# Graph network on one core: each step's tile, ring slot and PSUM bank worked out in registers from its block number

## The chip, the cores and the metric

One core of a Trainium2 chip runs the whole program. The metric is the device time of one execution in microseconds (us), the median of three runs. Lower is better. The reader will meet five engines: PE (TensorE, matrix products), DVE (VectorE), ACT (ScalarE), POOL (GpSimd) and SP (SyncE, which issues DMAs). Each engine has a sequencer that takes one instruction after the other: the engine's own work, and also waits and register arithmetic. In the profile a name with a q behind it (PEldq, DVEq, POOLq) is such a sequencer's own instruction.

## The reference, cut to what matters

Four graph layers over 12,500 nodes of 64 features and 212,500 edges. The edges are sorted by target `dst`. Each layer adds to `x` what it computes from `h = relu(layernorm(x))`:

```
L0: support = h @ hamilton; out[src] += edge_weight * support[dst]; x += tanh(batchnorm(out))
L1: rst[dst] += (h * deg_out**-.5 @ W)[src]; x += rst * deg_in**-.5 + bias
L2: agg[dst] += relu(h[src] + edge_attr); x += relu((h + agg) @ W1 + b1) @ W2 + b2
L3: m = batchnorm(relu(batchnorm([h[dst], edge_attr] @ W1a)) @ W1b); seg[src] += m; x += node_model(h, seg / count, u)
```

What matters here are the sums over edges into nodes: one into `src` in L0, one into `dst` in L1, one into `dst` in L2 and one into `src` in L3.

## The kernel before, in words

The edges are cut into 1,661 tiles of 128 (padded to `TP` = 1,664), the nodes into `NB` = 98 blocks of 128. A sum over edges is a walk over (tile, block) pairs. With the edges sorted by the key that they are summed over, each tile touches few neighbouring blocks, and all pairs form one staircase of `KS` = 1,760 steps: step k handles tile t and block b with t + b = k. In each step DVE compares a tile's keys with the numbers of a block's 128 nodes (a one-hot matrix, 128 by 128, four buffers), and PE multiplies it with the tile's rows, which lie in a ring of `RING` = 128 slots in SBUF.

Which pair belongs to a step depends on the data. `plan_edges` works it out once and stores it as integer rows in the SBUF tensor `plans`:

- `m.plan`: three rows (block, tile, slot) for edges in the order of `dst`. They are used by `scatter_by_source` and by `gather_by_tile` for layers 1 and 2.
- `m.plan2`: two rows for edges in the order of `src`, interleaved: (block, tile) and (slot, bank). They are used by `sum_by_source` (layer 0's second half) and by `gather_by_tile` for layer 3. They go through four DMAs of 4-byte elements to DRAM (L284) and two DMAs back (L288).

While an engine walks the staircase, its sequencer loads the numbers of the next steps into registers with one load instruction (line 605 in the helper `run_values`, TENSOR_LOAD in the profile). `group` loads 8 values, for 8 steps of one row. `pairs_of` loads 32 values, two for each of 16 steps. The registers are then turned into addresses by register arithmetic. The program packs neighbouring products, sums and subtractions of registers into one instruction (FUSED_REGOPS in the profile). An operation that stands alone is ALU_OP.

Stages in the order of time:

- `plan_edges`, then layer 0's node product.
- `scatter_by_source`: makes a record for each edge and scatters it into the order of `src` with one indirect DMA a tile (POOL, L841).
- `sum_by_source`: SP streams the records in chunks of `CH` = 16 tiles (L870); it issues a chunk once the steps are through that free its slots, 14 steps ahead of the chunk's first step. POOL copies the indices out (L893, L894) and gives DVE leave in units of 8 steps (`room`, L886). DVE writes the one-hot matrix (L911) after PE is through with step k-4 (L910). PE waits for it (L944 computes the count to wait for, L600 is the wait) and multiplies into one of 8 PSUM banks (L946). A float32 product is two loads of weights and two matmuls. Here both the slot and the bank are addresses from registers.
- `gather_by_tile` for layers 1, 2 and 3: POOL gathers 128 rows a tile with one indirect DMA (L1190), and waits until the slot's last user is through, 30 steps behind. In layers 2 and 3 DVE adds the edge's part (L1063) and ACT applies relu (L1175). DVE writes the one-hot matrix (L1067), PE multiplies (L1121), and DVE adds the product to the block's sum (L1076). In layers 1 and 3 PE also multiplies the tile with itself (L1134, L1144). In layer 3 DVE scales each chunk (L1049). PE's waits are L1115, and the counts for them are computed at L1113.

Each stage is a loop of 13 rounds of 128 steps and ends with 96 steps (a loop of 3 times 32) without new tiles.

Of the kernel before, what the change touches and what calls it, by code (L numbers as in the profile page):

```python
# [12 lines left out]
ENG = mybir.EngineType  # L13

P = 128
# [71 lines left out]
def allocate(nc, ctx):  # L87
# [53 lines left out]
    m.plan2 = plans[0:64, :]  # L141
    m.plan = [plans[64:65, 0:KC * P], plans[64:65, KC * P:2 * KC * P], plans[96:97, 0:KC * P]]
# [83 lines left out]
def plan_edges(nc, m, a):  # L226

    with ExitStack() as ctx:
# [33 lines left out]
        def _(sp):  # L262
# [20 lines left out]
            for r in range(4):  # L283
                sp.dma_start(m.plan2_rows[r // 2, :].rearrange("(c p a) -> a p c", p=P, a=2)[r % 2], rows_i[:, 1, r, :],  # L284
                             allow_slow_non_contiguous=True).then_inc(s["plan2_out"], 16)
            sp.wait_ge(s["plan2_out"], 64)
            for r in range(2):
                sp.dma_start(m.plan2[32 * r:32 * r + 1, :], m.plan2_rows[r, :].rearrange("(a k) -> a k", a=1)).then_inc(s["plan2_in"], 16)  # L288
# [321 lines left out]
def ahead(k, n):  # L610

    return k + 1 + n
# [13 lines left out]

def scatter_by_source(nc, m, a):
# [219 lines left out]
def sum_by_source(nc, m, sums):  # L847
# [8 lines left out]
    with ExitStack() as ctx:  # L856
# [45 lines left out]
        def _(dve):  # L902
# [11 lines left out]
            def beats(base, units, chunk):  # L914
                tiles, blocks = [], []
                for j in range(units):
                    if j % CH == 0:
                        here, there = pairs_of(nc, ENG.DVE, m, 0, base + j, (SPARE - 1, TP - 1))
                        blocks += here
                        tiles += there  # L920
                    if chunk is not None and j % CH == 0:
                        dve.wait_ge(s["unpacked"], chunk + j // CH + 1)
                    if j % 8 == 0:
                        dve.wait_ge(s["room"], base + j + 8)
                    match(base, j, tiles, blocks)
# [9 lines left out]
        def _(pe):  # L935
            pe.sem_inc(s["summed"], SLACK)

            def beats(base, units):
                for j in range(units):
                    if j % CH == 0:  # L940
                        slots, banks = pairs_of(nc, ENG.PE, m, 1, base + j, (RING - 1, BANK_COUNT - 1))
# [4 lines left out]
                    nc.tensor.matmul(m.banks[:, bass.ds(banks[j % CH] * BANK, RW)], m.onehot[:, j % 4, :],  # L946
                                     m.rec_ring[:, bass.ds(slots[j % CH] * REC, RW)],
# [20 lines left out]
def gather_by_tile(nc, m, a, layer):  # L968
# [15 lines left out]
    with ExitStack() as ctx:  # L984
# [6 lines left out]
        targets = m.sorted_src if layer == 3 else m.dst  # L991
# [35 lines left out]
        def _(dve):  # L1027
# [50 lines left out]
            def beats(base, units, i):  # L1078
                tiles, blocks = [], []
                for j in range(units + 2):  # L1080
                    if j < units:
                        if layer == 3 and j % CH == 0:
                            here, there = pairs_of(nc, ENG.DVE, m, 0, base + j, (SPARE - 1, TP - 1))
                            blocks += here
                            tiles += there
                        elif layer != 3 and j % 8 == 0:
                            blocks += group(nc, ENG.DVE, m.plan, 0, base + j, SPARE - 1)
                            tiles += group(nc, ENG.DVE, m.plan, 1, base + j, TP - 1)
# [14 lines left out]
        def _(pe):  # L1103
# [7 lines left out]
            def step(base, j, slot_no):  # L1111
                k = base + j
                pe.wait_ge(s["onehot"], ahead(k, EARLY))  # L1113
# [9 lines left out]
            def beats(i, last=False):  # L1123
                for j in range(RING):
                    c = j // CH
                    if layer == 3 and j % CH == 0:
                        numbers = pairs_of(nc, ENG.PE, m, 1, i * RING + j, (RING - 1, BANK_COUNT - 1))[0]
                    elif layer != 3 and j % 8 == 0:
                        numbers = group(nc, ENG.PE, m.plan, 2, i * RING + j, RING - 1)
# [21 lines left out]
            with pe.Fori(0, LAG // TAIL) as i:  # L1151
                for j in range(TAIL):
                    if layer == 3 and j % CH == 0:
                        numbers = pairs_of(nc, ENG.PE, m, 1, i * TAIL + TP + j, (RING - 1, BANK_COUNT - 1))[0]
                    elif layer != 3 and j % 8 == 0:
                        numbers = group(nc, ENG.PE, m.plan, 2, i * TAIL + TP + j, RING - 1)
# [700 lines left out]
```

## Time and profile before

| | us |
|---|---|
| median of 3 runs | 11087.54 |
| lowest, highest | 11085.03, 11087.65 |
| the profiled execution's own time | 11095.03 |
| its span, first to last instruction | 11093.3 |
| mean granted TensorE clock | 0.521 |

The span is what the trace covers. The own time of that execution is 1.7 us more. All durations of the rows below come from this one execution. The clock is a share of TensorE's full speed.

### The profile page before, as it was taken

How to read it: one execution, taken by the hardware profiler on the slowest of the kernel's cores; microseconds unless marked ns; L12 is line 12 of the kernel's file. 1: busy time of each engine (PE TensorE's matmuls, PEld its weight loads, DVE VectorE, ACT ScalarE, POOL GpSimd, SP SyncE). 2: the span in 40 equal slices, each digit the busy share in tenths (PEclk: the TensorE clock that was granted, in tenths of full speed). 3: DMA queues.
4: the chain of work that ended last, by engine and by line, in shares of the span. 5: the costliest groups of instructions: out<-in, count | busy, mean ns of one | idle time of the engine just before them, and what ended most of it. 6: DMA issues, size and time to landing. Idle time of an engine off the chain costs nothing. (4 is left out here: it accounts for less than half of the span.)

```text
span 11093.3 us, 191807 instructions
## 1 busy us (share of the span) xinstructions
PE 7342.7 (66%) x27426; PEld 5792.6 (52%) x27427; DVE 6036.9 (54%) x25199; ACT 2007.5 (18%) x7994; POOL 6503.5 (59%) x6969
## 2 busy tenths in 40 slices
PE   0655555555577758888888555555656788888886
PEld 0544444444577756666666333333434566666665
DVE  7666666666555554444444555555555355555553
ACT  3233333333100010000000022222221122122221
POOL 0466666666300037777777377777772577777770
PEclk9555555555555555555555555555556555555556
DMA  2222222232233312222222122222220222222220
GB/s 41 74 89 88 86 90 88 85 91 86 91 117 117 117 40 54 54 54 54 54 52 54 36 53 54 54 54 52 54 54 14 64 81 81 78 81 81 80 75 12
DMA packets 398422, 757.34 MB, mean 68 GB/s; under 512 B 205481, under 2 KB 208585, under 8 KB 370508
## 3 DMA queue, kind: packets, MB, share of 16 engines
q1 hardware_dynamic: 183966, 470.72, 14.0%
q0 software_dynamic: 212992, 275.61, 10.6%
q14 instruction: 984, 8.06, 0.2%
q10 hardware_dynamic: 432, 2.16, 0.0%
q8 instruction: 48, 0.79, 0.0%
HBM read 620.49 MB, written 127.51 MB: 67 GB/s over the span
## 5 line engine op out<-in xcount | busy, mean ns | idle before, releaser
L1190 POOL DMA_INDIRECT arena<-node_table,idx x4992 | 4765.2, 955 | 1763.4 <-issue 1103.4
L1121 PE MATMUL banks<-arena,onehot 128*128 x10560 | 3691.1, 463 | 1299.5 <-ACT arena L1175 555.5
L1121 PEld LDWEIGHTS banks<-arena,onehot 128*128 128x128 f32 x10560 | 2639.1, 311 | 2169.2 <-issue 1821.3
L841 POOL DMA_INDIRECT sorted_edges<-arena,idx x1664 | 1612.8, 969 | 1015.3 <-issue 625.4
L1067 DVE TENSOR_SCALAR onehot<-iota_row,block_base,edge_tables 128x128 f32<-128x128 f32 x5280 | 1879.8, 358 | 396.1 <-PE banks L1121 296.7
L1076 DVE TENSOR_TENSOR arena<-arena,banks 128x65 f32 (+2 forms) x5280 | 1283.8, 243 | 1370.3 <-PE banks L1121 1341.6
L1175 ACT ACTIVATE arena<-arena 128x64 f32<-128x64 f32 x3328 | 854.2, 257 | 3370.4 <-DVE arena L1063 3369.2
L786 PE MATMUL banks<-w_pair,arena 128*128 128x128 f32 x1664 | 662.2, 501 | 1182.3 <-ACT arena L821 1181.9
L1063 DVE TENSOR_TENSOR arena<-arena 128x64 f32<-128x64 f32 x3328 | 759.5, 228 | 1125.3 <-DMA arena<-node_table,idx 1041.6
L786 PEld LDWEIGHTS banks<-w_pair,arena 128*128 128x128 f32 x1664 | 417.2, 311 | 1338.6 <-ACT arena L821 1338.0
L1144 PE MATMUL banks<-arena 128*64 128x65 f32 x3322 | 795.4, 343 | 392.7 <-ACT arena L1175 392.7
L946 PE MATMUL banks<-arena,onehot 128*128 x3520 | 779.4, 419 | 274.5 <-DVE onehot L911 274.5
L946 PEld LDWEIGHTS banks<-arena,onehot 128*128 128x128 f32 x3520 | 759.2, 332 | 294.7 <-issue 294.7
L791 PEld LDWEIGHTS banks<-arena,onehot 128*128 128x128 f32 x3520 | 854.9, 331 | 89.4 <-issue 87.6
L791 PE MATMUL banks<-arena,onehot 128*128 x3520 | 849.0, 397 | 78.6 <-DVE onehot L740 78.2
L911 DVE TENSOR_SCALAR onehot<-iota_row,block_base,edge_tables 128x128 f32<-128x128 f32 x1760 | 577.4, 345 | 439.7 <-POOLq L886 219.0
L1134 PE MATMUL banks<-arena 128*64 128x64 f32 x3328 | 791.0, 341 | 20.9 <-issue 12.9
L816 ACT ACTIVATE arena<-arena,edge_tables 128x64 f32<-128x64 f32 x1664 | 488.7, 341 | 1737.2 <-DVE arena L750 1675.9
L1144 PEld LDWEIGHTS banks<-arena 128*64 128x64 f32 x3322 | 481.0, 206 | 600.5 <-ACT arena L1175 425.0
L740 DVE TENSOR_SCALAR onehot<-arena,block_part 128x128 f32 x1760 | 555.6, 316 | 317.4 <-PE banks L791 293.5
L750 DVE TENSOR_TENSOR arena<-arena,banks 128x64 f32 x1760 | 387.5, 220 | 553.8 <-PE banks L791 547.9
L1134 PEld LDWEIGHTS banks<-arena 128*64 128x64 f32 x3328 | 480.4, 205 | 223.6 <-issue 31.9
(263 smaller groups left out, 3529.8 us busy)
## 6 DMA issues: line engine op xcount, KB each, us to landing
arena<-sorted_edges SPq DMA_DIRECT2D x208, 1048.0 KB, 4.9
arena<-in_attr_t SPq DMA_DIRECT2D x208, 512.0 KB, 3.6
arena<-node_table,idx POOLq DMA_INDIRECT x4992, 2.4
arena<-row_keys SPq DMA_DIRECT2D x110, 512.0 KB, 4.8
arena<-in_attr_pairs SPq DMA_DIRECT2D x104, 512.0 KB, 5.7
sorted_edges<-arena,idx POOLq DMA_INDIRECT x1664, 2.3
node_table<-arena SPq DMA_DIRECT2D x3, 3136.0 KB, 8.8
idx<-src_index SPq DMA_DIRECT2D x208, 8.0 KB, 1.7
```

The lines of the kernel that those rows point to most:

```text
L786: nc.tensor.matmul(m.psum[4 + n % 2][:, 0:P], m.pair_ring[c % 2][:, n % 8 * P:(n % 8 + 1) * P], m.w_pair[:, :], start=True, stop=True).the ...
L791: nc.tensor.matmul(m.psum[j % 4][:, 0:D], m.onehot[:, j % 4, :], m.support[:, bass.ds(blocks[j] * D, D)], start=True, stop=True).then_inc( ...
L841: nc.gpsimd.indirect_dma_start(m.sorted, bass.IndirectOffsetOnAxis(ap=m.idx[:, j % (4 * CH):j % (4 * CH) + 1], axis=0), m.out_ring[:, slot ...
L946: nc.tensor.matmul(m.banks[:, bass.ds(banks[j % CH] * BANK, RW)], m.onehot[:, j % 4, :], m.rec_ring[:, bass.ds(slots[j % CH] * REC, RW)], ...
L1063: v.tensor_tensor(slot(j), slot(j), other, ALU.add).then_inc(s["sum"], 1)
L1067: v.tensor_scalar(m.onehot[:, j % 4, :], m.iota_row[:, :], m.block_base[:, bass.ds(blocks[j], 1)], targets[:, bass.ds(tiles[j], 1)], ALU.a ...
L1076: v.tensor_tensor(rows, rows, m.psum[j % 4][:, 0:width], ALU.add).then_inc(s["added"], 1)
L1121: nc.tensor.matmul(to, m.onehot[:, j % 4, :], rows, start=True, stop=True).then_inc(s["summed"], 1)
L1134: done = nc.tensor.matmul(m.psum[GRAM][0:D, 0:D], attr, attr, start=False, stop=False, skip_group_check=True)
L1144: nc.tensor.matmul(m.psum[GRAM][0:D, 0:RW], slot(j)[0:lanes, :], slots[0:lanes, j * RW:(j + 1) * RW], start=False, stop=False, skip_group_ ...
L1175: a_.activation(slot(j), slot(j), ACT.Relu).then_inc(s["message"], 1)
L1190: nc.gpsimd.indirect_dma_start(slot(j), None, m.table, bass.IndirectOffsetOnAxis(ap=m.idx[:, j:j + 1], axis=0)).then_inc(gathered[j % 32], 16)
```

## The change

PE and DVE load only block numbers, 8 at a time, in `sum_by_source` and in the three `gather_by_tile` stages. The rest is register arithmetic: tile = k - block, slot = (k + 1760 - block) & 127, bank = block & 7. `m.plan2`'s second row is replaced by `m.source_plan`, a row of block numbers alone. The interleaved (block, tile) row stays for POOL's `room`. The plan goes out in three DMAs in place of four. `scatter_by_source` is unchanged.

```diff
-            for r in range(4):
-                sp.dma_start(m.plan2_rows[r // 2, :].rearrange("(c p a) -> a p c", p=P, a=2)[r % 2], rows_i[:, 1, r, :],
+            for r in range(2):
+                sp.dma_start(m.plan2_rows[0, :].rearrange("(c p a) -> a p c", p=P, a=2)[r], rows_i[:, 1, r, :],
                              allow_slow_non_contiguous=True).then_inc(s["plan2_out"], 16)
...
+            sp.dma_start(m.plan2_rows[1, 0:KC * P].rearrange("(c p) -> p c", p=P), rows_i[:, 1, 0, :],
+                         allow_slow_non_contiguous=True).then_inc(s["plan2_out"], 16)
...
+            sp.dma_start(m.source_plan[0], m.plan2_rows[1, 0:KC * P].rearrange("(a k) -> a k", a=1)).then_inc(s["plan2_in"], 16)
...
+def within(nc, n, most):
+
+    return nc.s_assert_within(n, 0, most, skip_runtime_bounds_check_because="the plan bounds them")
+
+
+def blocks_of(nc, engine, plan, k):
+
+    return run_values(nc, engine, plan[0][:, bass.ds(k, 8)], SPARE - 1)
...
@@ sum_by_source, DVE
-                    if j % CH == 0:
-                        here, there = pairs_of(nc, ENG.DVE, m, 0, base + j, (SPARE - 1, TP - 1))
-                        blocks += here
-                        tiles += there
+                    if j % 8 == 0:
+                        blocks += blocks_of(nc, ENG.DVE, m.source_plan, base + j)
+                        tiles += [within(nc, base + (j + e) - blocks[j + e], TP - 1) for e in range(8)]
...
@@ sum_by_source, PE
-                    if j % CH == 0:
-                        slots, banks = pairs_of(nc, ENG.PE, m, 1, base + j, (RING - 1, BANK_COUNT - 1))
+                    if j % 8 == 0:
+                        blocks = blocks_of(nc, ENG.PE, m.source_plan, base + j)
+                    slot = within(nc, (base + (j + KS * RING) - blocks[j % 8]) & (RING - 1), RING - 1)
+                    bank = within(nc, blocks[j % 8] & (BANK_COUNT - 1), BANK_COUNT - 1)
...
-                    nc.tensor.matmul(m.banks[:, bass.ds(banks[j % CH] * BANK, RW)], m.onehot[:, j % 4, :],
-                                     m.rec_ring[:, bass.ds(slots[j % CH] * REC, RW)],
+                    nc.tensor.matmul(m.banks[:, bass.ds(bank * BANK, RW)], m.onehot[:, j % 4, :],
+                                     m.rec_ring[:, bass.ds(slot * REC, RW)],
...
@@ gather_by_tile, DVE
-                        if layer == 3 and j % CH == 0:
-                            here, there = pairs_of(nc, ENG.DVE, m, 0, base + j, (SPARE - 1, TP - 1))
-                            blocks += here
-                            tiles += there
-                        elif layer != 3 and j % 8 == 0:
-                            blocks += group(nc, ENG.DVE, m.plan, 0, base + j, SPARE - 1)
-                            tiles += group(nc, ENG.DVE, m.plan, 1, base + j, TP - 1)
+                        if j % 8 == 0:
+                            blocks += blocks_of(nc, ENG.DVE, plan, base + j)
+                            tiles += [within(nc, base + (j + e) - blocks[j + e], TP - 1) for e in range(8)]
...
@@ gather_by_tile, PE
-            def step(base, j, slot_no):
+            def step(base, j, block_no):
                 k = base + j
+                slot_no = within(nc, (base + (j + KS * RING) - block_no) & (RING - 1), RING - 1)
...
-                    if layer == 3 and j % CH == 0:
-                        numbers = pairs_of(nc, ENG.PE, m, 1, i * RING + j, (RING - 1, BANK_COUNT - 1))[0]
-                    elif layer != 3 and j % 8 == 0:
-                        numbers = group(nc, ENG.PE, m.plan, 2, i * RING + j, RING - 1)
+                    if j % 8 == 0:
+                        numbers = blocks_of(nc, ENG.PE, plan, i * RING + j)
```

## Rows read from the trace of the kernel before

**Rows 1.** Busy time by stretch: scatter, sum_by_source, layer 1, its last 96 steps.

```profile
core 0: us, PE busy (x) PEld busy (x) DVE busy (x) ACT busy (x) POOL busy (x), PEclk, DMA share, GB/s
300.00:2890.00 2590.00, 1334.72 (x5160) 1168.41 (x5160) 1645.97 (x8894) 863.49 (x4132) 1592.31 (x1643) 0.50 0.28 87
2929.00:3955.00 1026.00, 779.36 (x3520) 759.17 (x3520) 581.12 (x1762) 44.49 (x196) 37.55 (x209) 0.50 0.33 111
4064.00:6146.00 2082.00, 1749.12 (x6616) 1307.36 (x6616) 876.53 (x3312) 0.00 (x0) 1567.12 (x1655) 0.50 0.23 53
6146.00:6222.00 76.00, 53.33 (x203) 46.11 (x202) 43.45 (x179) 0.00 (x0) 8.51 (x9) 0.50 0.06 5
```

**Rows 2.** POOL's gathers (L1190) in layers 1, 2 and 3.

```profile
L1190 POOL DMA_INDIRECT arena<-node_table,idx x1651: 941/947/1041, 4074.5 to 6139.9; - x184
...
L1190 POOL DMA_INDIRECT arena<-node_table,idx x1650: 941/947/1021, 6310.1 to 8384.7; - x184
...
L1190 POOL DMA_INDIRECT arena<-node_table,idx x1650: 941/947/1763, 8697.8 to 10789.6; - x184
```

**Rows 3.** PE in order of time, six matmul pairs of layer 3.

```profile
9504.43 0.48 PE L1144 MATMUL banks<-arena 128*64 128x65 f32 x2 [1.49 <-ACT arena L1175]
...
9505.46 0.48 PE L1144 MATMUL banks<-arena 128*64 128x65 f32 x2
...
9506.49 0.48 PE L1144 MATMUL banks<-arena 128*64 128x65 f32 x2
...
9507.52 0.48 PE L1144 MATMUL banks<-arena 128*64 128x65 f32 x2
```

**Rows 4.** sum_by_source, POOL's first copy and SP's stream, six chunks.

```profile
L893 POOL CAST edge_tables<-arena x7: 206/207/210, 3242.1 to 3295.7; 128x16 int32 x7
...
DMA to landing us min/median/max: 4.8/4.9/5.0
```

**Rows 5.** sum_by_source in order of time: one chunk.

```profile
3297.43 1.11 DVE L911 TENSOR_SCALAR onehot<-iota_row,block_base,edge_tables 128x128 f32<-128x128 f32 x4 [2.29 <-POOLq L886]
3298.10 6.90 PEld L946 LDWEIGHTS banks<-arena,onehot 128*128 128x128 f32 x32 [1.97 <-issue]
3298.11 7.08 PE L946 MATMUL banks<-arena,onehot 128*128 x32 [1.78 <-DVE onehot L911]
3298.97 5.04 DVE L911 TENSOR_SCALAR onehot<-iota_row,block_base,edge_tables 128x128 f32<-128x128 f32 x12 [0.42 <-PE banks L946]
3299.43 0.33 SPq L870 DMA_DIRECT2D arena<-sorted_edges  x1
```

**Rows 6.** Register instructions of sum_by_source: count, ns min/median/max, first and last start.

```profile
L605 PEldq TENSOR_LOAD <-plans x110: 2127/2131/3442, 2931.8 to 3944.4; - x110
L605 DVEq TENSOR_LOAD <-plans x110: 2098/2102/2329, 2936.1 to 3943.8; - x110
...
L944 PEldq ALU_OP  x1760: 32/32/36, 2934.2 to 3952.8; - x196
...
L600 PEldq EVENT_SEMAPHORE  x1760: 51/51/51, 2939.3 to 3952.9; - x196
...
L946 PEldq FUSED_REGOPS  x1760: 74/74/84, 2939.4 to 3953.0; - x196
...
L911 DVEq FUSED_REGOPS  x1760: 80/80/94, 2938.8 to 3952.4; - x196
```

**Rows 7.** PE's first four steps after a load: L944 in a narrow window, twice.

```profile
L944 PEldq ALU_OP  x4: 32/32/32, 3297.8 to 3298.8; - x4
...
L944 PEldq ALU_OP  x4: 32/32/32, 3262.0 to 3263.1; - x4
```

**Rows 8.** Loads and register instructions elsewhere: scatter, POOL, layer 1's last steps.

```profile
L791 PEldq FUSED_REGOPS  x68: 46/46/46, 1000.6 to 1097.7; - x68
...
L1197 POOLq TENSOR_LOAD <-plans x220: 283/288/789, 2937.2 to 3900.8; - x110
...
L605 DVEq TENSOR_LOAD <-plans x13: 594/597/627, 6174.2 to 6210.0; - x13
...
L605 PEldq TENSOR_LOAD <-plans x6: 588/588/594, 6179.0 to 6208.4; - x6
L605 PEldq FUSED_REGOPS  x4: 51/51/51, 6178.9 to 6202.5; - x4
...
L1121 PEldq FUSED_REGOPS  x55: 55/55/55, 6175.3 to 6214.3; - x55
```

**Rows 9.** The plan's way out and back in plan_edges (L284, L288).

```profile
L284 SPq DMA_DIRECT2D plan_rows<-rows_i x4: 364/868/3896, 223.6 to 225.8; - x4
...
L288 SPq DMA_DIRECT2D plans<-plan_rows x2: 238/246/255, 245.2 to 245.5; - x2
```

More of the change, by code:

```diff
@@ L141, in allocate @@
     m.plan2 = plans[0:64, :]
+    m.source_plan = [plans[32:33, 0:KC * P]]
     m.plan = [plans[64:65, 0:KC * P], plans[64:65, KC * P:2 * KC * P], plans[96:97, 0:KC * P]]
@@ L282, in _ @@
             sp.wait_ge(s["tiles2"], 6)
-            for r in range(4):
-                sp.dma_start(m.plan2_rows[r // 2, :].rearrange("(c p a) -> a p c", p=P, a=2)[r % 2], rows_i[:, 1, r, :],
+            for r in range(2):
+                sp.dma_start(m.plan2_rows[0, :].rearrange("(c p a) -> a p c", p=P, a=2)[r], rows_i[:, 1, r, :],
                              allow_slow_non_contiguous=True).then_inc(s["plan2_out"], 16)
-            sp.wait_ge(s["plan2_out"], 64)
-            for r in range(2):
-                sp.dma_start(m.plan2[32 * r:32 * r + 1, :], m.plan2_rows[r, :].rearrange("(a k) -> a k", a=1)).then_inc(s["plan2_in"], 16)
+            sp.dma_start(m.plan2_rows[1, 0:KC * P].rearrange("(c p) -> p c", p=P), rows_i[:, 1, 0, :],
+                         allow_slow_non_contiguous=True).then_inc(s["plan2_out"], 16)
+            sp.wait_ge(s["plan2_out"], 48)
+            sp.dma_start(m.plan2[0:1, :], m.plan2_rows[0, :].rearrange("(a k) -> a k", a=1)).then_inc(s["plan2_in"], 16)
+            sp.dma_start(m.source_plan[0], m.plan2_rows[1, 0:KC * P].rearrange("(a k) -> a k", a=1)).then_inc(s["plan2_in"], 16)
             sp.wait_ge(s["plan2_in"], 32)
@@ L990, in gather_by_tile @@
         GRAM = 4
-        targets = m.sorted_src if layer == 3 else m.dst
+        plan, targets = (m.source_plan, m.sorted_src) if layer == 3 else (m.plan, m.dst)
         index = m.dst_index if layer == 3 else m.src_index
@@ L1152, in _ @@
                 for j in range(TAIL):
[L1153 to L1156, printed above, removed]
+                    if j % 8 == 0:
+                        numbers = blocks_of(nc, ENG.PE, plan, i * TAIL + TP + j)
                     step(i * TAIL + TP, j, numbers[j % len(numbers)])
```

## Prediction

> **What bounds the kernel now.** I read the busy times by stretch first, because the stages have different limits. The stretch of scatter_by_source [rows 1] is untouched by the change, so its 2590 us stay.
>
> In the three gather stages the reader should look at the pace of POOL's indirect DMAs [rows 2]. Layer 1 starts 1651 of them in 2065.4 us, 1.252 us each; layers 2 and 3 take 1.258 and 1.269. The instruction alone holds 0.947 us, and POOL's wait on PE concerns a step 30 back, so PE and DVE follow POOL here. What cover do they have? PE is the busier: where it catches up after a pause in layer 3, one step of four matmuls takes 1.03 us (9504.43, 9505.46, 9506.49, 9507.52) [rows 3], against POOL's 1.25. That leaves 0.22 us a step, or 1.8 us for 8 steps. Only each stage's last 96 steps run without POOL; layer 1's take about 75 us [rows 1].
>
> The stage that has no POOL above it is sum_by_source, 1026 us [rows 1]. One chunk of 16 steps takes (3295.7 - 3242.1) / 6 = 8.93 us [rows 4]. Within a chunk PE does 32 matmuls in 7.08 us [rows 5], 0.215 us each (31 intervals, the last one's 0.42 taken off), so 0.43 us a step and 6.9 us for 16. The rest, about 2.05 us, is the pause around the 32-value loads of PE and DVE, 2.13 and 2.10 us [rows 6]; both engines make them at the same place. The matmuls set the pace in between because PE's sequencer is quicker: freed after a load, it starts four steps in 1.0 to 1.1 us [rows 7], so 0.35 us a step. This 0.35 is the number on which everything turns. Its own instructions are 0.032 (the count), 0.051 (the wait) and 0.074 (both addresses, packed) [rows 6]: 0.157. The other 0.19 is what lies between four instructions (the matmul is the fourth), about 0.05 each.
>
> The Trainium skill (DMA: Bandwidth & Descriptors, section on the anatomy of one DMA) puts a sequencer's dispatch at about 50 ns; the row agrees with it, and the sum would not change by it.
>
> **Loads.** In sum_by_source a chunk has one 32-value load on each engine; it gets two of 8 values. An 8-value load takes 0.588 on PE and 0.597 on DVE [rows 8]. With its address (0.051) and two gaps of 0.05 it holds PE's sequencer 0.74 us, so 1.48 a chunk in place of 2.13 + 0.06 + 0.1 = 2.3. A gain of 0.8 us a chunk if nothing else moved. In layers 1 and 2 DVE has two 8-value loads for 8 steps and gets one; in layer 3 both engines go from 32 values to twice 8. All of that lies under POOL's pace except in the last 96 steps.
>
> The Trainium skill (same page, section on latency and other measured facts) names a floor of about 600 ns for such a load and says that unrolling amortizes it; this would speak against splitting a load. The rows do not show a floor of that size: one value takes 0.288 on POOL, 8 take 0.597, 32 take 2.10 [rows 6, 8], so the time follows the values. By the page two loads would be 1.2 us a chunk instead of my 1.48, 31 us less over 110 chunks.
>
> **Register arithmetic on PE in sum_by_source.** Before, a step needs six operations (slot times 131 times 4 plus a base, bank times 512 times 4 plus a base), packed in one instruction of 0.074. After, it also needs an addition, a subtraction and an AND for the slot, and an AND for the bank. No register instruction in this program holds an AND, so the trace doesn't show its price or whether it packs. Two bounds. If all packs, the packed rows give about 0.009 an operation (three take 0.046, six 0.074 [rows 6, 8]); ten don't look likely in one instruction, as no packed row here has more than six; two instructions add 0.04 + 0.018 + 0.05, about 0.11: the sequencer needs 0.46. If an AND stands alone, like the addition at L944 (0.032), it also cuts the pack in front of it and behind it. Then a step is: count 0.032, wait 0.051, add and subtract 0.040 (between 0.032 for one and 0.046 for three), AND 0.032, three packed 0.046, AND 0.032, three packed 0.046. That is 0.279 and, with the matmul, eight gaps of 0.052: 0.695 us. I take this end: the packed operations that the program has are products, sums and comparisons, and an AND is nearest to the lone operation's row. The values are written ahead of the wait but used at the matmul; if they are worked out ahead, the six address operations stay one pack and one instruction goes: about 0.63.
>
> So PE's sequencer, at 0.695 us, takes over from the matmuls at 0.43. A sequencer that is late all the time hides no load: a chunk is 16 x 0.695 + 1.48 = 12.6 us. The stream can follow: a chunk's DMA lands 4.9 us after issue [rows 4] and is issued some 2 us into the chunk before (3299.43 after 3297.43 [rows 5]), so with POOL's copies it needs about 8.2 us. DVE pays too (one subtraction, one addition, perhaps a second pack, 0.1 us a step) but needs less than 0.4. Against 8.93, a chunk loses 3.68 us; 1760 steps are 110 chunks: **+405 us**.
>
> **The same arithmetic in the gather stages.** PE's slot needs add, subtract and AND more: 0.040 + 0.032 and two gaps, 0.17 to 0.19 us a step, in a sequencer that waits for data most of each 1.25 us. I cost it at nothing under POOL; the cover is the 0.22 us of rows 3. If it added to the matmuls instead of running ahead of them, 1.03 + 0.19 + 0.74 / 8 = 1.31 us would pass POOL's 1.25; that is a rival.
>
> **Last 96 steps.** Layers 1 and 2: 12 groups of 8 steps, each without one DVE load (0.65 us), against a PE sequencer at about 0.55 us a step where DVE now needs nearly 0.5, so some 0.4 us back. Layer 3 about even. Between -20 and +20 us for the three; I take **-5**.
>
> **Plan.** Four DMAs of single elements leave from 223.6 and the loads back start at 245.2 [rows 9], with DVE idle. One in four fewer: a quarter of 21.6 us at most, nothing at least. I take **-5**.
>
> **Sum.** 405 - 5 - 5 = +395 us on the profiled span of 11093.3 (own time 11095.0), so 11488; on the median of 11087.5, which is 7.5 below that execution, 11482. I say 11480.
>
> **Rivals.**
>
> 1. *Likeliest, 0.50*: AND alone, addresses at the matmul. Gap of 0.048 to 0.06 us: a step of 0.66 to 0.76, with the small terms 11420 to 11550.
> 2. *Partly packed, 0.30*: the arithmetic ahead of the wait (0.63 a step: a chunk of 11.6, +290, 11370), or the AND packs at a dearer price (0.54 a step: 10.1, +130, 11210). In between: 11190 to 11420. For it: the code asks for slot and bank ahead of the wait. Against: the other addresses belong to the line of the matmul [rows 6].
> 3. *Other side, faster, 0.10*: all packs and runs ahead, so that PE's sequencer stays below the matmuls' 0.43 us. That 0.43 is the point that decides. Then a chunk is 6.9 plus what two loads leave open, but not less than the stream's 8.2 us: 110 x -0.7 = -77, with the small terms 11000. At 0.46 a step the loads are no longer hidden, 7.4 + 1.5 = 8.9, and there is no change: 0.03 for within 0.2%.
> 4. *PE also passes POOL in layers 1 and 3, 0.07*: 0.06 us on 1664 steps twice adds 200 us and more, 11680. Against it: PE's sequencer has waits on data to run into, and catches up at the matmuls' pace [rows 3].
>
> **Range and chances.** A measurement of this kernel tells about 0.2% (22 us) from no change. From 11190 to 11550 rivals 1 and 2 lie inside; rival 3 with no change (0.13) and rival 4 (0.07) are left out, 2 in 10. The likeliest one's own range is 11420 to 11550. Faster 0.10, within 0.2% 0.03, slower 0.87.
>
> **What the profile after would show.** POOL's first copy (L893) every 12.6 us in sum_by_source; PE waiting for "issue" instead of for DVE, its matmuls in pairs with gaps; lone ALU_OPs at L946 or at the lines of slot and bank, 32 ns each, two a step; 8-value loads near 0.59 in every stage after the scatter. POOL's pace in layer 1 stays at 1.252. I am wrong if L946 has only packed instructions (then rival 2 or 3), or if POOL's pace in layer 1 or 3 moves (rival 4). In layer 3 the one slow POOL instruction of up to 1.763 us [rows 2] may move a little either way; I give it nothing.

## The result and the profile after

The changed kernel takes 11648.1 us (median of 8 runs, 11644.2 to 11653.3) where the kernel before takes 11084.9 (8 runs, 11081.8 to 11087.7): a ratio of 1.0508, interval 1.0497 to 1.052. It is 563 us slower. The forecast was 11480, so its sign was right, and the range (to 11550) missed the time. The profiled execution has a span of 11658.6 us against 11093.3, 565 more.

Where do the 565 us lie? First the stretches, as in [rows 1]: scatter, sum_by_source, layer 1, its last 76 us.

```profile
300.00:2890.00 2590.00, 1336.62 (x5166) 1170.10 (x5166) 1646.18 (x8904) 864.55 (x4137) 1594.61 (x1645) 0.50 0.28 87
2926.00:4484.00 1558.00, 1204.50 (x3520) 881.46 (x3520) 612.62 (x1762) 44.49 (x196) 37.94 (x208) 0.50 0.21 73
4594.00:6676.00 2082.00, 1756.26 (x6612) 1306.22 (x6612) 986.03 (x3309) 0.00 (x0) 1567.26 (x1655) 0.50 0.23 53
6676.00:6752.00 76.00, 59.59 (x200) 47.05 (x198) 47.21 (x175) 0.00 (x0) 9.39 (x10) 0.50 0.06 5
```

The matmuls of sum_by_source (3520, as before) now spread over 1558 us in place of 1026: 532 of the 565 us. The clock is the same in both (0.50, the lower level). In layer 1 VectorE is busier (986 against 877 us), yet the same 1655 gathers fit in 2082 us.

Then the gathers of all three layers, from first to last, the kernel before (L1190) and the changed one (L1197):

```profile
L1190 POOL DMA_INDIRECT arena<-node_table,idx x1664: 941/947/1041, 4074.5 to 6156.3; - x185
...
L1190 POOL DMA_INDIRECT arena<-node_table,idx x1664: 941/947/1021, 6310.1 to 8402.3; - x185
...
L1190 POOL DMA_INDIRECT arena<-node_table,idx x1664: 941/947/1763, 8697.8 to 10807.4; - x185
```

```profile
L1197 POOL DMA_INDIRECT arena<-node_table,idx x1664: 941/947/1015, 4604.4 to 6687.2; - x185
...
L1197 POOL DMA_INDIRECT arena<-node_table,idx x1664: 941/947/1015, 6844.2 to 8937.2; - x185
...
L1197 POOL DMA_INDIRECT arena<-node_table,idx x1664: 941/947/1972, 9236.0 to 11363.0; - x185
```

A layer is the last start less the first: 2081.8, 2092.2 and 2109.6 us before; 2082.8, 2093.0 and 2127.0 after. What lies between the layers, and from the last gather to the end of the span, holds the last 96 steps of a layer, which run without POOL, and node work that the change leaves alone: 153.8, 295.5 and 285.9 before; 157.0, 298.8 and 295.6 after, 16 us more in all. So: sum_by_source about +530, last steps +16, layer 3 +17, the rest within 2.

Inside sum_by_source the reader should look at PE's register instructions, which answer to [rows 6]: count, then min/median/max in ns.

```profile
L958 PEldq ALU_OP  x1760: 36/36/36, 2930.0 to 4482.2; - x196
...
L603 PEldq EVENT_SEMAPHORE  x1760: 51/51/51, 2936.1 to 4482.3; - x196
...
L960 PEldq FUSED_REGOPS  x5280: 46/46/99, 2936.2 to 4482.9; - x196
L960 PEldq ALU_OP  x3520: 32/34/36, 2936.4 to 4482.8; - x196
...
L608 PEldq TENSOR_LOAD <-plans x220: 587/591/772, 2929.2 to 4476.2; - x110
...
L924 DVEq FUSED_REGOPS  x1760: 180/180/203, 2935.5 to 4480.6; - x196
```

One pack a step has become three packs and two lone instructions (5280 + 3520 over 1760 steps). A window as narrow as one step tells the three packs apart: two of 46 and one of 78, with the first pack of the row belonging to the step ahead.

```profile
L960 PEldq FUSED_REGOPS  x4: 46/46/78, 3289.6 to 3290.4; - x4
...
L960 PEldq ALU_OP  x2: 32/34/36, 3290.1 to 3290.3; - x2
```

In order of time, PE's weight loads no longer stand in an unbroken row as in [rows 5]: they come in pairs, about 0.77 us apart, with the engine waiting for "issue" in between, and after a load of registers (before 3296.60) 1.0 us of nothing.

```profile
3294.31 0.50 PEld L960 LDWEIGHTS banks<-arena,onehot 128*128 128x128 f32 x2 [0.26 <-issue]
3295.10 0.50 PEld L960 LDWEIGHTS banks<-arena,onehot 128*128 128x128 f32 x2 [0.28 <-issue]
...
3296.60 0.50 PEld L960 LDWEIGHTS banks<-arena,onehot 128*128 128x128 f32 x2 [1.00 <-issue]
...
3297.39 0.50 PEld L960 LDWEIGHTS banks<-arena,onehot 128*128 128x128 f32 x2 [0.29 <-issue]
3298.15 0.50 PEld L960 LDWEIGHTS banks<-arena,onehot 128*128 128x128 f32 x2 [0.26 <-issue]
3298.93 0.50 PEld L960 LDWEIGHTS banks<-arena,onehot 128*128 128x128 f32 x2 [0.28 <-issue]
```

### The profile page after: what moved, and what is told of

The parts are those of the page before. It is cut to its first block and busy times, and to the rows that moved or that the text cites. A ratio compares the mean times of both kernels' runs of the same rounds, so it can differ in the third digit from the quotient of the medians.

```text
span 11658.6 us, 210617 instructions
## 1 busy us (share of the span) xinstructions
PE 7850.8 (67%) x27426; PEld 5922.7 (51%) x27427; DVE 6422.4 (55%) x25199; ACT 2007.3 (17%) x7994; POOL 6523.2 (56%) x6969
## 5 line engine op out<-in xcount | busy, mean ns | idle before, releaser
L1197 POOL DMA_INDIRECT arena<-node_table,idx x4992 | 4784.3, 958 | 1766.6 <-issue 1134.5
L1132 PE MATMUL banks<-arena,onehot 128*128 x10560 | 3740.9, 464 | 1277.3 <-ACT arena L1182 522.7
L1132 PEld LDWEIGHTS banks<-arena,onehot 128*128 128x128 f32 x10560 | 2647.0, 311 | 2215.1 <-issue 1913.2
L1081 DVE TENSOR_SCALAR onehot<-iota_row,block_base,edge_tables 128x128 f32<-128x128 f32 x5280 | 1944.1, 368 | 362.5 <-PE banks L1132 122.5
L960 PE MATMUL banks<-arena,onehot 128*128 x3520 | 1204.5, 445 | 381.6 <-DVE onehot L924 245.3
L960 PEld LDWEIGHTS banks<-arena,onehot 128*128 128x128 f32 x3520 | 881.5, 311 | 704.7 <-issue 704.7
L924 DVE TENSOR_SCALAR onehot<-iota_row,block_base,edge_tables 128x128 f32<-128x128 f32 x1760 | 608.9, 346 | 939.1 <-PE banks L960 871.5
L804 PE MATMUL banks<-arena,onehot 128*128 x3520 | 849.2, 397 | 78.8 <-DVE onehot L753 78.4
L804 PEld LDWEIGHTS banks<-arena,onehot 128*128 128x128 f32 x3520 | 855.2, 332 | 89.7 <-issue 87.9
L1153 PEld LDWEIGHTS banks<-arena 128*64 128x64 f32 x3322 | 480.8, 206 | 582.0 <-ACT arena L1182 417.3
```

What stands on the lines that cost most here:

```text
L804: nc.tensor.matmul(m.psum[j % 4][:, 0:D], m.onehot[:, j % 4, :], m.support[:, bass.ds(blocks[j] * D, D)], start=True, stop=True).then_inc( ...
L960: nc.tensor.matmul(m.banks[:, bass.ds(bank * BANK, RW)], m.onehot[:, j % 4, :], m.rec_ring[:, bass.ds(slot * REC, RW)], start=False, stop= ...
L1081: v.tensor_scalar(m.onehot[:, j % 4, :], m.iota_row[:, :], m.block_base[:, bass.ds(blocks[j], 1)], targets[:, bass.ds(tiles[j], 1)], ALU.a ...
L1132: nc.tensor.matmul(to, m.onehot[:, j % 4, :], rows, start=True, stop=True).then_inc(s["summed"], 1)
L1153: nc.tensor.matmul(m.psum[GRAM][0:D, 0:RW], slot(j)[0:lanes, :], slots[0:lanes, j * RW:(j + 1) * RW], start=False, stop=False, skip_group_ ...
L1197: nc.gpsimd.indirect_dma_start(slot(j), None, m.table, bass.IndirectOffsetOnAxis(ap=m.idx[:, j:j + 1], axis=0)).then_inc(gathered[j % 32], 16)
```

## The experiments

A handy gauge of sum_by_source is POOL's first copy of each chunk, 104 of them: the last start less the first, over 103, is the mean time of a chunk. Before and after the change:

```profile
L893 POOL CAST edge_tables<-arena x104: 203/207/210, 2937.0 to 3888.6; 128x16 int32 x104
```

```profile
L906 POOL CAST edge_tables<-arena x104: 203/207/306, 2934.2 to 4378.6; 128x16 int32 x104
```

That is 9.24 and 14.02 us; 4.78 us x 110 chunks = 526 us. In the table, "step" is the mean distance of PE's count instruction, the first step of a chunk and those with a load left out (where PE waits by two, half of that).

| kernel | us | ratio (interval) | chunk us | step us |
|---|---|---|---|---|
| before | 11085 | | 9.24 | 0.43, 0.35 catching up |
| after | 11648 | 1.0508 (1.0497 to 1.052) | 14.02 | 0.773 |
| e1 VectorE of sum_by_source alone | 11147.9 | 1.0056 (1.004 to 1.0073) | 9.73 | |
| e2 sum_by_source alone | 11626.5 | 1.0489 (1.0468 to 1.051) | 14.03 | 0.773 |
| e3 gathers alone | 11106.2 | 1.002 (1.001 to 1.003) | | |
| e4 remainder for AND | 11371.9 | 1.0259 (1.0239 to 1.028) | 11.72 | 0.622 |
| e5 16 values for 8 steps | 11096.7 | 1.0009 (1.0 to 1.0018) | 9.24 | |
| e6 one AND | 11304.6 | 1.0197 (1.0182 to 1.0213) | 11.19 | 0.540 |
| e7 PE of sum_by_source alone | 11643.9 | 1.0504 (1.0485 to 1.0523) | 14.22 | |
| e8 VectorE, 16 for 16 | 11101.0 | 1.0014 (1.0005 to 1.0023) | 9.22 | |
| e9 addition only | 11611.9 | 1.0476 (1.046 to 1.0492) | 13.68 | 0.750 |
| e10 wait by two | 11473.5 | 1.0353 (1.0337 to 1.0369) | 12.46 | 0.667 |
| e11 16 slots | 11130.2 | 1.0043 (1.0029 to 1.0058) | 9.53 | 0.496 |
| e12 16 slots, wait by two | 11172.2 | 1.0082 (1.0068 to 1.0095) | 9.92 | |
| e13 ring of 8 | 11628.8 | 1.0493 (1.0477 to 1.0509) | 13.89 | 0.773 |
| e14 e12 with the ring of 8 | 11034.5 | 0.9957 (0.9944 to 0.9971) | 8.76 | 0.403 |
| e15 the change again | 11642.6 | | 14.03 | 0.773 |

**e1, e2, e3: which part.** Each keeps one part of the change and puts the lines of before back elsewhere; the plan then has the rows of both kernels, five DMAs out instead of four. For e1, in sum_by_source's PE (in e2 and e1 the gathers too, in e3 VectorE and PE of sum_by_source):

```
-                    if j % 8 == 0:
-                        blocks = blocks_of(nc, ENG.PE, m.source_plan, base + j)
-                    slot = within(nc, (base + (j + KS * RING) - blocks[j % 8]) & (RING - 1), RING - 1)
-                    bank = within(nc, blocks[j % 8] & (BANK_COUNT - 1), BANK_COUNT - 1)
+                    if j % 16 == 0:
+                        slots, banks = pairs_of(nc, ENG.PE, m, 1, base + j, (RING - 1, BANK_COUNT - 1), 16)
+                    slot, bank = slots[j % 16], banks[j % 16]
```

> The change only on VectorE in sum_by_source: it loads 8 block numbers and works out the tile; TensorE there, and both engines in the three gather stages, load what they loaded before. The plan has both old rows and the new one, five DMAs out in place of four, about +5 us. Theory (TensorE's sequencer is the cause): TensorE keeps its pace of 0.43 us a step and its 2.1 us load a chunk, so 11075 to 11105. Rival (VectorE's packed address instruction, 180 ns after against 80 before, sets the pace): most of the 532 us that sum_by_source lost comes back here, 11450 and more.

> The whole change in sum_by_source (both engines), the gather stages as before, both old plan rows kept (+5 us). Theory: the loss sits in this stage, +532 us by the two traces, so 11610 to 11640. Rival: the gather stages carry a share because TensorE passes GpSimd's pace there; then 11500 or less.

> The whole change in the three gather stages, sum_by_source as before, both old plan rows kept (+5 us). Theory: the loss here is the small rest, about +33 us (3 us in each of the last-96-steps of layers 1 and 2, 27 in layer 3), so 11110 to 11135. GpSimd's pace 1.252 in layer 1, 1.279 in layer 3. Rival: 0, the 33 us came from elsewhere, 11090.

e2 came out as expected, and e3 4 us under its band: the cost is nearly all in sum_by_source, and the parts add up (542 + 22 against 563; each of the two also pays for the extra DMA, about 5 us). e1 missed both bands: VectorE alone costs 63 us. Its trace in order of time shows why.

```profile
3293.86 3.49 PEld L960 LDWEIGHTS banks<-arena,onehot 128*128 128x128 f32 x16 [2.03 <-issue]
...
3297.20 1.38 DVE L925 TENSOR_SCALAR onehot<-iota_row,block_base,edge_tables 128x128 f32<-128x128 f32 x4 [0.74 <-PE banks L960]
3297.81 2.42 PEld L960 LDWEIGHTS banks<-arena,onehot 128*128 128x128 f32 x11 [0.47 <-issue]
```

PE stops twice in a chunk: 2.03 us for its own load, and 0.47 us after 8 steps, where VectorE makes its second load while PE has none. Two engines that feed each other through four buffers can load at the same place for the price of one; loads at different places are paid one by one.

**e4: AND or the arithmetic.** The change with another way to write the same two numbers (the slot in the gather stages is a remainder too):

```
-                    slot = within(nc, (base + (j + KS * RING) - blocks[j % 8]) & (RING - 1), RING - 1)
-                    bank = within(nc, blocks[j % 8] & (BANK_COUNT - 1), BANK_COUNT - 1)
+                    slot = within(nc, (base + (j + KS * RING) - blocks[j % 8]) % RING, RING - 1)
+                    bank = within(nc, blocks[j % 8] % BANK_COUNT, BANK_COUNT - 1)
```

> As the changed kernel, but the two ANDs of TensorE's slot and bank are written as remainders (% 128, % 8; same values), which the program can pack with the products and sums: two packed instructions for the addresses in place of three packed and two lone ones. Theory (what costs is that an AND stands alone and cuts the packs: three instructions of about 54 ns gap each and two of 32 to 36 ns): a step falls from 0.77 to between 0.54 and 0.65 us, a chunk of 16 to 10.2 to 12.0, so 11260 to 11460. Rival (the subtraction with a register as its second operand is the dear part, or a remainder costs as much as the AND and its gap): 0.72 us a step and more, 11560 and more.

As expected, 11372. The lone instructions are gone from PE's step; two packs remain, 188 and 89 ns, as all of the stage and then a window of one step show:

```profile
L960 PEldq FUSED_REGOPS  x3520: 89/142/230, 2935.2 to 4225.4; - x196
...
L960 PEldq FUSED_REGOPS  x2: 89/138/188, 3290.0 to 3290.4; - x2
```

The step falls from 0.773 to 0.622 us. So a remainder packs and an AND does not, and 276 us of the loss hang on the ANDs standing alone and cutting the packs; in sum_by_source alone the traces give 257 us (layer 1's gathers start at 4347.0 in place of 4604.4).

**e5: the loads alone.** The kernel before, with `pairs_of` called for 8 steps:

```
-                    if j % CH == 0:
-                        slots, banks = pairs_of(nc, ENG.PE, m, 1, base + j, (RING - 1, BANK_COUNT - 1))
+                    if j % 8 == 0:
+                        slots, banks = pairs_of(nc, ENG.PE, m, 1, base + j, (RING - 1, BANK_COUNT - 1), 8)
```

> The kernel before, with every load of 32 values for 16 steps (PE and VectorE, sum_by_source and layer 3) cut into two loads of 16 values for 8 steps; the plan row of the change is there too, with one DMA more (about +5 us, as in e3). No arithmetic on registers. Theory: the loss is in the arithmetic alone, and the time of a load follows its values (16 values 1.1 us), so the pauses of a chunk stay at 2 x 1.1 us and PE catches up twice at 0.35 us a step: 11070 to 11105. Rival: splitting the loads costs by itself (a floor for each load, or a pause that PE and VectorE do not share): 0.4 us a chunk or more, over 11125.

As the theory has it: 11 us over before, of which about 5 are put down to the plan's extra DMA, and a chunk of 9.24 us as before. Splitting a load costs nothing here if both engines split it at the same places.

**e6: one lone instruction.** The kernel before, with one AND that changes no value:

```
-                    nc.tensor.matmul(m.banks[:, bass.ds(banks[j % CH] * BANK, RW)], m.onehot[:, j % 4, :],
+                    nc.tensor.matmul(m.banks[:, bass.ds((banks[j % CH] & (BANK_COUNT - 1)) * BANK, RW)], m.onehot[:, j % 4, :],
```

> The kernel before with one thing more: an AND with 7 on the bank (which leaves it as it is) in PE's step of sum_by_source. e4 and the trace of after say that an AND stands alone (32 to 36 ns) and cuts the pack of 74 ns in two of 46. PE's sequencer then needs 32 + 51 + 46 + 32 + 46 ns and six gaps of 54 ns, 0.53 us a step, where the matmuls need 0.43 and the sequencer needed 0.35. Theory (the sequencer becomes the bound once it passes 0.43): 0.10 us x 1760 and the lost catching up after each load, 0.3 us a chunk: +175 to +240 us, 11260 to 11325. Rival (register work is mostly hidden beneath the matmuls, and only what the loads add was exposed): under 11150.

```profile
L946 PEldq FUSED_REGOPS  x3520: 46/46/46, 2938.5 to 4169.5; - x196
...
L946 PEldq ALU_OP  x1760: 36/36/36, 2938.6 to 4169.4; - x196
```

219 us for one AND a step, inside the band. The pack of 74 is now two of 46 around an AND of 36. The commonest step is 0.528 us, as worked out beforehand. This one run holds the whole mechanism: PE's sequencer had 0.351 us of work under 0.427 us of matmuls; two more instructions put it over, and from there on everything counts, the hidden catching up after a load too.

**e7, e8: VectorE's share.** e7 is e2 with VectorE's block of before. e8 is e1 with

```
-                    if j % 8 == 0:
-                        blocks += blocks_of(nc, ENG.DVE, m.source_plan, base + j)
-                        tiles += [within(nc, base + (j + e) - blocks[j + e], TP - 1) for e in range(8)]
+                    if j % CH == 0:
+                        blocks += blocks_of(nc, ENG.DVE, m.source_plan, base + j, CH)
+                        tiles += [within(nc, base + (j + e) - blocks[j + e], TP - 1) for e in range(CH)]
```

> In sum_by_source PE works from block numbers as after the change and VectorE as before (32 values for 16 steps); the gathers as before. Theory: PE's sequencer is the bound at 0.77 us a step, VectorE's part is hidden behind it, since it is four one-hots ahead and its 2.1 us load fits under 3.1 us: 11580 to 11630, e2's 11626 less at most 45. Rival: the losses of e1 (+63) and of PE add up in e2: 11550 to 11570.

> e1 with one change: VectorE loads its 16 block numbers in one load for 16 steps, at the place where PE loads its 32 values, instead of 8 and 8. The arithmetic on VectorE is that of e1 (180 ns packs). Theory: e1's +63 us are its second load of a chunk, which no load of PE covers, 0.65 us x 110 = 70; here that goes: 11075 to 11105. Rival: e1's +63 us are VectorE's dearer pack: 11140 to 11155 again.

e8 confirms the reading of e1: with one load a chunk at PE's place, 11101, though VectorE's pack still takes 180 ns against 80 before. e7 missed: PE alone costs 17 us more than PE and VectorE together. The traces show where: at the start of each round of 128 steps VectorE has no lead: its load (from 3057.6 in e7's second round) begins after PE's (3057.1), and PE waits for the first one-hot. In e7 that load has 32 values (2.11 us), in e2 8 (0.60 us). First e7, then e2, at the second round:

```profile
3061.28 0.69 PE L962 MATMUL banks<-arena,onehot 128*128 x2 [4.04 <-DVE onehot L925]
```

```profile
3059.56 2.77 PE L961 MATMUL banks<-arena,onehot 128*128 x7 [2.65 <-DVE onehot L925]
```

PE's first step of a round takes 3.1 to 3.6 us in e7 and 1.9 to 2.2 in e2, twelve times, about 15 of the 17 us. The stage's loss is PE's in any case: VectorE's part of the change takes those 17 back.

**e9: what makes 78 ns.** A plan row holds a constant less the block number:

```
-                    slot = within(nc, (base + (j + KS * RING) - blocks[j % 8]) & (RING - 1), RING - 1)
-                    bank = within(nc, blocks[j % 8] & (BANK_COUNT - 1), BANK_COUNT - 1)
+                    slot = within(nc, (base + j + less[j % 8]) & (RING - 1), RING - 1)
+                    bank = within(nc, (less[j % 8] * 7) & (BANK_COUNT - 1), BANK_COUNT - 1)
```

> The change, with one plan row more for PE in sum_by_source: it holds a constant less the block number, so that the slot is an addition of two registers and an AND, no subtraction (bank: that row's value times 7, AND 7). In after's trace the pack of addition and subtraction took 78 ns on PE. Theory (the subtraction, or packing it, is what is dear; a lone addition of two registers takes 36 like the other lone ones): a step has as many instructions as after, 36 + 51 + 36 + 36 + 55 + 32 + 46 ns in place of 36 + 51 + 78 + 36 + 46 + 32 + 46, 33 ns less, 58 us over 1760 steps: 11575 to 11605. Rival (a second operand in a register is dear, whatever the operation): the addition shows 70 ns or more and the time stays at 11635 to 11660.

```profile
L960 PEldq ALU_OP  x8: 32/36/39, 3296.5 to 3298.9; - x8
...
L960 PEldq FUSED_REGOPS  x5: 46/60/60, 3296.7 to 3299.0; - x5
...
L960 PEldq FUSED_REGOPS  x3523: 46/60/78, 2947.4 to 4455.6; - x196
...
L960 PEldq FUSED_REGOPS  x1: 78/78/78, 4374.2 to 4374.2; - x1
```

The first two lines are a window of three steps, the third is the whole stage, the last a window of one instruction. 36 us less than the change; the theory's band began at 43, since the lone addition of two registers took 39 ns, not 36, and the pack with the multiplication 60, not 55. The rival falls for an operation that stands alone: a second register operand cost 3 ns there. In a pack it is another matter. The change's pack with a subtraction of a register takes 78 ns for two operations on PE, VectorE's 180 in place of 80. And e9 has three packs more than two a step (3523 against 3520; the last line is one of them): at the first step of each of the last three rounds the program packs the addition too, and these three, sums without any subtraction by the kernel's text, took 78, 78 and 73 ns. So the packing of an operation on two registers is what looks dear, and not the subtraction; three instructions show it, and no run varies it alone. e9 also moves the large constant `KS * RING` into the plan row; VectorE's dear pack never held it.

**e10: two instructions fewer.** The change, with

```
-                    pe.wait_ge(s["onehot"], k + 1)
-                    settle(pe)
+                    if j % 2 == 0:
+                        pe.wait_ge(s["onehot"], k + 2)
+                        settle(pe)
```

> The change, with PE in sum_by_source counting and waiting for VectorE's one-hots only at every second step, for two at once. It takes the count (36 ns), the wait (51 ns) and two gaps (108 ns) out of every second step. Theory (the time is that of PE's sequencer, instruction by instruction): 0.098 us a step x 1760 = 172 us less, 11460 to 11500. Rival (something else than the number of instructions sets the 0.77 us, VectorE's answer for one): over 11550.

175 us less, where durations and gaps made 172. PE's sequencer is the bound, instruction by instruction.

**e11 to e14: toward a better kernel.** e11 loads 16 slots and gets the bank from them, and VectorE loads 16 block numbers as in e8; layers 1 and 2 are as in the kernel before, and in layer 3 PE loads 16 slots and VectorE 8 block numbers. e12 adds e10's wait; e14 adds a ring of eight one-hots (the second cut below); e13 is that ring on the change itself.

```
-                    if j % 8 == 0:
-                        blocks = blocks_of(nc, ENG.PE, m.source_plan, base + j)
-                    slot = within(nc, (base + (j + KS * RING) - blocks[j % 8]) & (RING - 1), RING - 1)
-                    bank = within(nc, blocks[j % 8] & (BANK_COUNT - 1), BANK_COUNT - 1)
+                    if j % CH == 0:
+                        slots = run_values(nc, ENG.PE, m.plan2[0:1, bass.ds(base + j, CH)], RING - 1)
+                    slot = slots[j % CH]
+                    bank = within(nc, (slot * 7 + j % 8) % BANK_COUNT, BANK_COUNT - 1)
...
-                dve.wait_ge(s["summed"], k - 3 + SLACK)
+                dve.wait_ge(s["summed"], k + (SLACK - 7))
```

> A way to load half as much without the dear arithmetic. In sum_by_source PE loads 16 slots for 16 steps and works out the bank as (7 x slot + step) mod 8, a remainder, which packs; VectorE loads 16 block numbers for 16 steps as in e8. PE still waits at every step. By the rows of e4 a remainder adds 34 ns to a pack, so a step is 32 + 51 + 108 + 46 ns and five gaps of 54 ns, 0.507 us, over the matmuls' 0.43; a chunk is 8.1 + 1.3 = 9.4 us against 8.93. Theory: +50 us, 11110 to 11160. Rival (the halved load outweighs it, the sequencer is hidden to some part): under 11080.

> e11 with the wait at every second step. PE's sequencer then needs for two steps 32 + 51 + 2 x (108 + 46) ns and eight gaps of 54 ns, 0.41 us a step, just under the matmuls' 0.43, and a load of 16 values takes 1.1 us instead of 2.13. Theory: a chunk is 6.9 + 1.2 = 8.1 us in place of 8.93, 90 us less than before: 10985 to 11030. Rival: POOL's copies and the stream need 8.2 us a chunk or more, or the remainder's pack is dearer than 108 ns: 11030 to 11090.

> The change, with eight one-hots in the ring between VectorE and PE in sum_by_source instead of four. In after's trace some 650 of 1760 steps of PE take 0.786 us and not 0.756, and the first step of a chunk 0.2 us more in the mean. Theory (PE's sequencer alone sets the time; VectorE's answers are hidden behind it, the 30 ns are its own): 11630 to 11655. Rival (what the steps take above their instructions and gaps is VectorE being late with a one-hot): 28 us and more go, under 11620.

> e12 with the ring of eight one-hots. In e12's trace PE waited for the second of two one-hots, which VectorE makes only when PE has done the step four back: the two waited for each other, 0.86 and 1.29 us for two steps in turn. With eight buffers VectorE is far enough ahead. PE's sequencer needs 32 + 51 + 2 x (101 + 51) ns and eight gaps of 54 ns for two steps, 0.41 us a step, under the matmuls' 0.43; a load of 16 values holds it 1.3 us in place of 2.3. Theory: a chunk of 8.0 to 8.2 us in place of 8.93, 10975 to 11030. Rival: POOL's copies and the stream need more than 8.2 us a chunk, or the ring was not what held e12: 11040 or more.

e11 came as expected (packs of 101 and 51 ns, a load of 16 values 1.1 us). e12 missed: fewer instructions made it slower. In its order of time PE's weight loads pause 0.36 us after each 8 (four steps), and VectorE waits for PE after each four one-hots:

```profile
3296.58 1.78 PEld L962 LDWEIGHTS banks<-arena,onehot 128*128 128x128 f32 x8 [0.36 <-issue]
...
3297.55 1.62 DVE L925 TENSOR_SCALAR onehot<-iota_row,block_base,edge_tables 128x128 f32<-128x128 f32 x4 [0.52 <-PE banks L962]
3298.73 1.78 PEld L962 LDWEIGHTS banks<-arena,onehot 128*128 128x128 f32 x8 [0.37 <-issue]
```

A wait for two one-hots in a ring of four leaves only two buffers of lead. e14 shows that it was the ring: 11034.5, 48 us faster than before (11082.8 in the runs beside it), the only version that beats both kernels. Its matmuls run 16 steps in a row. It lands between its band (to 11030) and its rival's (from 11040):

```profile
3304.16 5.52 DVE L925 TENSOR_SCALAR onehot<-iota_row,block_base,edge_tables 128x128 f32<-128x128 f32 x16 [2.17 <-PE banks L962]
3305.25 6.90 PEld L962 LDWEIGHTS banks<-arena,onehot 128*128 128x128 f32 x32 [1.24 <-issue]
3305.26 7.09 PE L962 MATMUL banks<-arena,onehot 128*128 x32 [1.05 <-DVE onehot L925]
```

```profile
L900 POOLq EVENT_SEMAPHORE  x220: 17/17/17, 2935.2 to 3849.2; - x110
its engine sat idle before it (us, times) until:
who waited for it (us, times):
  DVE onehot L925: 142.0, 42
```

VectorE now waits 142 us for POOL, at the instruction behind POOL's copies (L900): the stream of chunks is the next bound, at a median of 8.6 us a chunk. The kernel before has 219 us in the same place of its profile, and there it means something else: at the chunk of [rows 5] POOL's leave came at 3296.5, while VectorE's own load ran from 3294.9 to 3297.0. In e14, at 3304.16, that load was long over, and POOL's leave (3303.7) came last. e13 is the control (1 us under its band): on the change the wide ring takes 19 us away, and PE's step stays 0.773 us; only the first step of a chunk falls, in the mean, from 0.957 to 0.827 us, and nearly all of that at the starts of rounds (1.8 to 2.3 us in the change, under 1.0 with the wide ring). The 0.773 are PE's own.

**e15: layer 3.**

> The changed kernel as it is, profiled a second time. In its first profile layer 3's gathers took 17 us more than before (2126.9 against 2109.6 us from first to last), in e3, whose gathers are the same, 4 us less. Theory (those 17 us belong to one execution, or to where layer 3 comes to lie against the transfers, and not to its register work): 2105 to 2120 us. Rival (they belong to the changed kernel): 2124 or more again.

```profile
L1197 POOL DMA_INDIRECT arena<-node_table,idx x1664: 940/944/1962, 9231.7 to 11345.3; - x185
```

2113.6 us from first to last: the same kernel, 13 us less than in its first profile. Layer 3's 17 us mostly belong to one execution. e8, with the gathers of before, shows the same spread:

```profile
L1204 POOL DMA_INDIRECT arena<-node_table,idx x1664: 940/944/1989, 8692.7 to 10813.3; - x185
```

That is 2120.6 us. The last steps repeat: 156.7, 296.4 and 295.7 us, together 14 us over before. They follow the gathers' code: e3, which has the changed gathers alone, is 19 us over before there, and e2, which has the old ones, 1 us under.

## Why the prediction was right and wrong

**Right: the bound and the mechanism.** sum_by_source was named as the stage that pays, PE's sequencer as what takes over from the matmuls, and 0.35 as "the number on which everything turns"; e6 shows it with one instruction. AND stands alone and cuts the pack on both sides, addresses are worked out at the matmul (L960), in the order given: count, wait, two packed, AND, three packed, AND, three packed. Rivals 2 and 3 fall, since an AND does not pack. Rival 4 falls too: layer 1's pace is (6687.2 - 4604.4) / 1663 = 1.252 us as before, and layer 3's, 1.279 and 1.271 in two profiles, lies about the 1.275 that e8's old gathers show.

**Wrong: the term "add and subtract 0.040".** It was bounded between 0.032 for one operation and 0.046 for three, all from rows of additions and products [rows 6, 8], and measured 0.078. The bound came from other operations than the one costed. Over 1760 steps this term is 67 us of what was missed, the largest part. The other terms of the same sum: count and first AND 0.036 each and not 0.032; the gap 0.054 on the average of eight and not 0.052 (0.055 to 0.061 between two register instructions, 0.078 for the two around the matmul). Together 0.325 + 8 x 0.054 = 0.757 us where the sum said 0.695; the gaps make 28 us of the difference, the count and the first AND 14. The 50 ns that the Trainium skill (DMA: Bandwidth & Descriptors, section on the anatomy of one DMA) gives for a sequencer's dispatch stand there as a part of a DMA's fixed cost; for PE's register instructions the measured gaps decide. The mean is 0.773, because about every second step takes 0.786, with 30 ns more in one of its gaps; e13 shows that VectorE is not the cause, and what is stays open (28 us).

Over a chunk: 16 x (0.773 - 0.695) = 1.25 us; the pauses of two loads came to 1.57 us in place of 1.48. So 12.6 becomes 13.9, and 14.02 with the first chunk of a round: 110 x 1.42 = 156 us too few. Of these, 34 come back, as the chunk of before is 9.24 us in the mean and not the 8.93 of the six in [rows 4]: 122 us of the 168 missed. The rest is the next two points and layer 3.

**Too small: what the likeliest case left open.** Its range took the gap as the only doubt (0.66 to 0.76 a step), and kept the subtraction at one value. With 0.078 in it, its upper end would have been 0.80 us a step, about 11660, and the range would have held the measured time. The upper end was also turned into time wrongly: 0.76 a step is 16 x 0.76 + 1.48 = 13.64 us a chunk, 4.71 over 8.93, so 11596 with the small terms and not 11550. Set right, it would still have missed 11648.

**Wrong sign, small: the last 96 steps.** Forecast -5, within ±20; measured +16 and +14 us in two profiles. About 10 of them lie behind layer 3, which was taken as even, and 3 each behind layers 1 and 2, where 0.4 us for 8 steps was to come back. There PE's and VectorE's sequencers are what the steps seem to run at, and each has more to do now; one VectorE load fewer does not pay for it. Which of the two engines costs it, no run parts.

**Nothing: the plan.** Forecast -5. The scatter's first indirect DMA starts at 394.0 us in the first profile of the change and at 397.6 in the second, at 395.9 before: no gain that shows.

**Missing though harmless: VectorE.** It was costed at nothing because its step stays under PE's. That holds in the full change (e7 against e2); but e1's 63 us show that its loads, if they had stood elsewhere than PE's, would have been paid. The forecast had noted that both engines load at the same place without saying what that was worth.

**The loads.** Their time follows their number of values: 0.288 us for one, 0.591 for 8, 1.105 for 16 (e5), 2.131 for 32, and e5 shows that two of 16 cost as much as one of 32. The Trainium skill (DMA: Bandwidth & Descriptors, section on latency and other measured facts) speaks of a floor of about 600 ns for each; the rows decide otherwise. The prediction's "31 us less" by that figure set the bare loads beside loads with their address and gaps; like for like, 0.600 us in place of 0.588 makes about 3 us more.

## What to carry to other kernels

Before register work is moved onto an engine that issues short instructions, set its sequencer's time per step (durations plus a gap for every instruction, nearly 60 ns here) beside the engine's own: under it, work is free; over it, one AND a step cost 219 us. Cost an operation only from rows of that operation, alone or packed as it will be, and where the trace has none, let its price range as widely as the dearest row of its kind. Where two engines feed each other through a few buffers, put their loads at the same place, and count the ring's depth before making a wait coarser.

## What the runs showed of the hardware

- On PE a lone register instruction takes 32 to 39 ns, a pack of three 46, of six 74, and 55 to 61 ns lie between any two: an AND in the middle of a pack costs 36 + 46 + 46 - 74 ns and two gaps, 0.17 us (e6: 0.528 against 0.351). The number of instructions counts more than the number of operations.
- A remainder packs, at some 34 ns above a plain operation (89 for a pack of four, 55 for a plain one [rows 8]); an AND never did. e4's pack of six, with the subtraction and a remainder, took 188 ns, some 40 more than these prices add up to, and why stays open.
- An operation on two registers took 39 ns alone (e9's addition). Packed, it was dear: a pack of two operations with a subtraction took 78 ns on PE, three packs with an addition 73 to 78 (e9), and VectorE's pack went from 80 to 180.
- A load costs about 60 ns for each further value: (2131 - 1105) / 16 = 64, (1105 - 591) / 8 = 64.
